# Four of eight bias additions on GpSimd moved from the end of step 1 to the beginnings of steps 2 to 5

## What was changed

The four additions for tiles 2, 3, 6 and 7 leave the end of GpSimd's step 1. One of them stands in each of steps 2 to 5, behind the low part of the first half of the outputs (`output_low(0)`) and ahead of the normalisation. An addition now waits until VectorE has added the output of the pair before to the same tile. VectorE waits for the first four additions ahead of the first output in step 2, and for each later one ahead of the output that follows it on that tile. The first batch keeps all eight in step 0.

```diff
--- before.py
+++ after.py
@@ -448,6 +448,10 @@
                         pool.tensor_tensor(acc[:, b % 2, t], acc[:, b % 2, t], bias_row[:], ALU.add) \
                             .then_inc(bias_added, 1)
 
+                def add_bias(t):
+                    pool.wait_ge(out_added, T * (o - 1) + t + 1)
+                    pool.tensor_tensor(acc[:, b % 2, t], acc[:, b % 2, t], bias_row[:], ALU.add).then_inc(bias_added, 1)
+
                 if j == LAST_PAIR:
                     output_low(0)
                     normalise_weights(0)
@@ -456,6 +460,8 @@
                     return
                 if out_proj:
                     output_low(0)
+                if b > 0 and 2 <= k <= 5:
+                    add_bias((2, 3, 6, 7)[k - 2])
                 if attend:
                     normalise_weights(0)
                 if n < PAIRS:
@@ -481,9 +487,6 @@
                     inverse_root(tops_of_step(n), top_ready, scaled_in(n), root_ready)
                 if attend:
                     weights_low(1, 1)
-                if k == 1 and proj and b > 0:
-                    add_biases(2)
-                    add_biases(3)
 
             run_steps(pool, step)
 
@@ -976,7 +979,9 @@
                     parity = pair // PAIRS % 2
                     dve.wait_ge(out_done, T * pair + t + 1)
                     if kp == 2 and t == 0:
-                        dve.wait_ge(bias_added, T * bp + T)
+                        dve.wait_ge(bias_added, T * bp + (T if bp == 0 else 4))
+                    if bp > 0 and (kp, t) in ((2, 2), (3, 3), (4, 6), (5, 7)):
+                        dve.wait_ge(bias_added, T * bp + 3 + kp)
                     if pair < PAIRS and t == 0:
                         dve.wait_ge(unit_o_ready, 2 * pair + 2)
                     if kp == 6 and bp < B and t in (4, 5, 6):
```

## The program it belongs to

```python
# x: (8, 1024, 512); 16 heads of 64; all float32
def reference(x, ...):
    xn = layernorm(x)
    Q, K, V = (xn @ W + b for W, b in ((Wq, bq), (Wk, bk), (Wv, bv)))    # per head
    scores = where(|i - j| <= 64, Q @ K.T, 0.0)                          # outside of the band 0, not -inf
    attention = softmax(scores) @ V
    ffn = per-channel small network of xn, with Win, W1, W2, Wout        # + bout
    return x + attention @ Wo + bo + ffn
```

## Where the time went without the edit

| | before |
|---|---|
| median of 3 runs | 1937.52 us (1933.26 to 1938.97) |
| the profiled execution: its time, its span | 1936.3 us, 1934.6 us |
| TensorE busy | 1838.0 us (95%) |
| GpSimd busy | 1592.3 us (82%) |
| VectorE busy | 1546.8 us (80%) |
| ScalarE busy | 1511.5 us (78%) |
| chain that ended last | PE 35%, POOL 35%, ACT 13%, issue 8%, DVE 6%, DMA 2% |

### Profiler output for the unedited kernel

How to read it: one execution, slowest core, us unless ns; L and a number is a source line. 1 busy time by engine, 2 the same in 40 slices (tenths; PEclk the granted TensorE clock), 3 DMA queues, 4 the chain that set the end, 5 groups by cost and what they waited for, 6 DMA issues and landing times.

```text
span 1934.6 us, 41951 instructions
## 1 busy us (share of the span) xinstructions
PE 1838.0 (95%) x13699; PEld 966.5 (50%) x13699; DVE 1546.8 (80%) x4207; ACT 1511.5 (78%) x4089; POOL 1592.3 (82%) x2248
## 2 busy tenths in 40 slices
PE   7889899999999999999999999999999999999996
PEld 4444455455554555455554455555455455554553
DVE  5889878887788877798777887788777897778776
ACT  4989887787787787887787887877787887778774
POOL 3788778987888977988879887898968987889874
PEclk8999999999999999999999999999999999999998
DMA  5578557776688666876659776787657866577666
GB/s 156 132 172 177 123 124 164 174 135 121 120 189 159 138 125 116 190 151 134 136 108 197 153 136 124 135 196 140 135 107 157 192 127 136 115 158 144 137 128 138
DMA packets 745593, 280.56 MB, mean 145 GB/s; under 512 B 682504, under 2 KB 694816, under 8 KB 745376
## 3 DMA queue, kind: packets, MB, share of 16 engines
q1 hardware_dynamic: 745328, 277.87, 69.4%
q10 hardware_dynamic: 48, 0.01, 0.0%
HBM read 84.84 MB, written 25.17 MB: 57 GB/s over the span
## 4 chain that ended last, share of the span: by engine, by line
PE 35%; POOL 35%; ACT 13%; issue 8%; DVE 6%; DMA 2%; SPq 0%; POOLq 0%; DVEq 0%; ACTq 0%
PE ps L1255 19%; POOL probs L426 17%; POOL p_lo L441 13%; PE ps L1270 6%; ACT probs L579 6%; PE ps L1305 3%; PE ps L1241 3%; DVE probs L939 2%; POOL acc L448 2%; POOL oT_lo L433 2%; PE ps L1280 1%; DMA pT_lo<-p_lo 1%; ACT o_sum L654 1%; PE ps L1292 1%; ACT oT_hi L650 1%
## 5 line engine op out<-in xcount | busy, mean ns | idle before, releaser
L1255 PE MATMUL ps<-xT_hi,w_split 128*128 128x512 f16 x3072 | 974.0, 382 | 16.6 <-DVE row_max L939 7.2
L441 POOL TENSOR_TENSOR p_lo<-probs,p_hi 128x256 f16<-128x256 f32 x1008 | 713.4, 708 | 76.5 <-POOL p_lo L441 0.4
L426 POOL TENSOR_SCALAR probs<-probs,inv_l,neg_e 128x256 f32<-128x256 f32 x1016 | 626.5, 632 | 118.3 <-DVE neg_e L958 118.0
L579 ACT ACTIVATE probs<-probs,neg_max 128x256 f32<-128x256 f32 x1024 | 505.8, 498 | 139.6 <-DVE neg_max L946 139.6
L1255 PE MATMUL ps<-xT_lo,w_split 128*128 128x512 f16 x1536 | 585.5, 381 | 0.0
L1255 PEld LDWEIGHTS ps<-xT_hi,w_split 128*128 128x128 f16 x3072 | 301.1, 98 | 400.0 <-issue 32.6
L939 DVE CUSTOM_DVE_ANT_0 probs<-ps,mask,unit_s 128x256 f32<-128x256 f32 x1024 | 432.9, 477 | 43.5 <-PE ps L1241 28.9
L986 DVE SCALAR_TENSOR_TENSOR acc<-ps,unit_o,acc 128x512 f32<-128x512 f32 x512 | 356.5, 738 | 19.0 <-PE ps L1270 18.7
L642 ACT ACTIVATE p_hi<-probs 128x1024 f16<-128x1024 f32 x256 | 267.8, 1053 | 64.0 <-POOL probs L426 63.5
L1270 PE MATMUL ps<-wo_split,oT_hi 128*128 128x512 f16 x1024 | 306.6, 381 | 9.4 <-DVE qT_lo L1028 4.2
L433 POOL TENSOR_TENSOR oT_lo<-o_sum,oT_hi 128x512 f16<-128x512 f32 x128 | 152.5, 1191 | 117.4 <-ACT o_sum L654 116.9
(11 more groups left out here) (117 smaller groups left out, 2351.6 us busy)
## 6 DMA issues: line engine op xcount, KB each, us to landing
w_split<-w_kept SPq DMA_DIRECT2D x168, 256.0 KB, 3.1
acc<-in_L_attn_x SPq DMA_DIRECT2D x14, 1024.0 KB, 7.4
out_x<-acc SPq DMA_DIRECT2D x14, 1024.0 KB, 5.8
wo_split<-wo_kept SPq DMA_DIRECT2D x56, 256.0 KB, 2.9
w_kept<-w_split SPq DMA_DIRECT2D x24, 256.0 KB, 3.1
pT_hi<-p_hi SPq DMA_TRANSPOSE x256, 3.2
pT_lo<-p_lo SPq DMA_TRANSPOSE x256, 3.3
acc<-in_L_attn_x SPq DMA_DIRECT2D x4, 512.0 KB, 5.7
```

Source lines behind the costliest of these rows:

```text
L426: pool.tensor_scalar(probs[:, h, t], probs[:, h, t], inv_l[:, c:c + 1], neg_e[:, c:c + 1], ALU.mult, ALU.add).then_inc(normed, 1)
L441: pool.tensor_tensor(p_split[lo][:, h, t], probs[:, h, t], p_split[hi][:, h, t], ALU.subtract).then_inc(p_lo, 1)
L579: act.activation(probs[:, h, t], probs[:, h, t], ACT.Exp, bias=neg_max[:, c:c + 1], accum_out=row_sum[:, c:c + 1])
L1255: last = pe.matmul(dst[:], w[wp][:, i, c], xT[xp][:, c, half * LINE:half * LINE + LINE], start=(c == 0 and a == 0), stop=(c == KC - 1 and ...
```

## A guess before measuring

TensorE was taken to bound the kernel (1838.0 of 1934.6 us busy); 1.5 to 2 us back in step 2 minus some 0.4 in steps 3 to 5, over seven batches, gave 9 us: 1929 us, range 1916 to 1942.

## Timing with the edit

About level: a run takes 0.42% less time than it did.

The kernel after takes 1930.2 us (median of 5 runs, 1927.95 to 1933.0) against 1937.1 us before (now also 5 runs, the three of the table before among them): a ratio of 0.9958 with a 95% interval of 0.9946 to 0.9971, so 6.9 us faster. The prediction was 1929 us.

The account below looks back on a forecast made before the run.

Parts of the forecast that it names:

- That GpSimd's queue held step 2: Step 2 and start of step 3: GpSimd, running behind without a gap, causes 3.7 us of TensorE idle time a batch.
- How much step 2 would give: Step 2's normalisation starts at about 803.2 instead of 804.37; 1.5 to 2 of 3.7 us a batch come back.
- That the additions fit into the 1.70 us that GpSimd idled ahead of the normalisation in steps 3 to 5: Behind the first output split in steps 3 to 5, each 1.24 us addition fits GpSimd's idle 1.70 us.
- a risk of some 0.5 us a step: Steps 2 to 5: stretched VectorE denominator operations may delay neg_e some 0.5 us each; some 0.4 us lost in steps 3 to 5.
- the sum: Step 2's gain minus the loss in steps 3 to 5: about 1.3 us a batch, seven batches, 9 us.
- The rival that would have made it slower: Steps 2 to 5: additions delay neg_e by their full 1.24 us, GpSimd passes half on; about 1944 us; chance of slower 0.19.

## Afterwards

### Why the prediction was right, and where its terms were off

**The main cause.** Before, the four additions (4.96 us) at the end of GpSimd's step 1 made the first normalisation of step 2 late. They held it in two ways: by GpSimd's own queue (the additions, then the output split, the low part of half of the outputs), and by stretching the small VectorE operations row_s and neg_e, the last of which releases the normalisation. With them moved it starts 2.47 us sooner, counted from the start of step 1's output split (30.52 against 32.99 us, mean of seven batches), and 7 x 2.47 = 17.3 us is what that could bring. The additions' new places take 3 x 0.37 x 7 = 7.8 us back in steps 3 to 5 (their 0.37 in step 2 is in the 2.47 already), which leaves 9.5; measured were 6.9 us (ratio 0.9958, 0.9946 to 0.9971, which holds 5.6 to 10.5 us), and the traces' seven batches are 8.6 us shorter.

**That GpSimd's queue held step 2: right.** With all four additions put at the beginning of step 2, where the output split no longer waits for them but the normalisation does, the kernel took 1938.8 us, as slow as before: taking them out of step 1 is worth nothing by itself. In that kernel neg_e was ready 1.2 us ahead of the normalisation in every batch, so only the queue held it. With nothing in place of the four it took 1916.8 us. One reading was too wide: of the 4.0 us that ScalarE waited for normalisations, 2.8 ended at 806.63 us, ahead of the stretch from 808 to 836 us that the prediction put them in.

**How much step 2 would give: named right, sized too small.** The prediction had the normalisation of step 2 about 1.2 us sooner and 1.5 to 2 us a batch back. It came 2.47 us sooner, and steps 1 and 2 together shortened by 2.25 us. GpSimd's queue alone left room for 4.96 - 1.24 = 3.7 us. The prediction's new start, 803.2 us in place of 804.37, is about where neg_e ended in the trace before:

```profile
802.33 0.95 DVE L958 SCALAR_TENSOR_TENSOR neg_e<-e,inv_l 128x8 f32<-128x8 f32 x1
803.22 1.15 POOL L433 TENSOR_TENSOR oT_lo<-o_sum,oT_hi 128x512 f16<-128x512 f32 x1
804.37 5.88 POOL L426 TENSOR_SCALAR probs<-probs,inv_l,neg_e 128x256 f32<-128x256 f32 x8
```

What neg_e would gain itself, it counted only as "a little". But row_s had taken 1.13 us there and neg_e 0.95, each 0.17 where nothing stretches it, so 1.7 us more were to be had by these two alone; in that batch the normalisation came 2.75 us sooner. In four of seven batches the queue had ended last, in three neg_e, by at most 0.5 us, so both limits had to move, and both did: in the mean row_s fell from 1.13 to 0.17 us, neg_e from 0.81 to 0.17.

**That the additions fit into the 1.70 us that GpSimd idled ahead of the normalisation in steps 3 to 5: wrong as a reason, since they are not free there.** Their time fits, their effect on VectorE doesn't. The prediction saw this as a risk of some 0.5 us a step and priced it at 0.4 us a batch, less than one such step. It was 0.37 us a step, and where GpSimd carries the loop from step to step it passed on whole: steps 4 and 5 both went from 27.68 to 28.07 and 28.11 us, 0.85 us a batch over steps 3 to 5. Left out altogether, the four additions gave 13.4 us more than the change did (1916.8 against 1930.2 us), so two thirds of the 20 us on offer were given back; by the traces' seven batches alone it was half, 9.5 of 18.1 us. Also the operation that was hit was another: not row_s but neg_max, just ahead of the denominators, which took 0.59 to 1.21 us beside all 28 additions.

**Why the sum held.** The gain in step 2 and the loss in steps 3 to 5 were about too small by half a microsecond a batch, with opposite signs: +2.25 - 0.85 = 1.4 us in steps 1 to 5 where 1.3 was predicted. The predicted 1929 us are close to the measured 1930.2 by this cancellation, which is luck, and not because each term was right.

**The rival that would have made it slower** (1944 us) supposed neg_e later by up to 1.24 us in each step and half passed on. It was 0.37 us, but all of it passed on; the mechanism is real and its size was too small to win.

**The lock between VectorE and GpSimd.** In the traces these small VectorE operations end with a GpSimd operation that was under way: neg_max and row_s (one input, up to 1.21 us instead of 0.17) and row_l and neg_e (two inputs, up to 1.18 and 0.96 us). The additions aren't alone in this: beside an output split row_l took 1.12 us in seven places of the kernel after, and beside GpSimd's subtractions for p_lo neg_max took up to 0.62. Those that don't wait are the reciprocal between them (0.20 us throughout) and the masking of the scores out of PSUM (0.48 us beside the additions). The Trainium skill, page "SBUF — State Buffer", section "Who interferes with whom", has one pair of ports that the two engines share under an exclusive lock, which VectorE needs for a `tensor_scalar` in a two-port mode or, against a GpSimd operation that reads SBUF, for two inputs in SBUF: the second to issue fully blocks until the first ends. This case's traces agree beside the additions, with neg_max ending at 828.29 us beside an addition that ended at 828.26. Beside GpSimd's normalisations they don't: neg_max stays at 0.17 to 0.20 us there, which no run here explains.

**What stays open.** No GpSimd operation was found that has the additions' length and leaves VectorE alone: scalar operations of 4.08 us in step 1 gave 1931.9 us, but row_s still took 0.98 us there in the mean. Part of the stretching came from the output split behind them, which was left in place. So how much of the late normalisation in step 2 would remain without stretching was not measured; the end of the output split (32.88 of 32.99 us) bounds what stretching added to that start at 0.1 us, but not what it did to ScalarE by way of neg_max. Of the 13.4 us between the times with the additions in steps 2 to 5 and without them, the seven batches show 9.5; in the profiled executions 2.9 of the rest arise ahead of the second batch, where both kernels are the same, so the additions' cost is better put at 9.5 to 10.4 us (28 x 0.37). Other places for them were not tried; the only other idle time in GpSimd's steps 3 to 5 is about 0.45 us ahead of the next output split, where it waits for ScalarE's o_sum.

### What to carry to other kernels

Idle time of an engine is only free if what is put there also leaves the engine alone that ends that idle time: look at what VectorE runs in GpSimd's gap, and count from the end of the inserted operation (here 0.84 us to the next normalisation), not from the sum of busy times. In the same gap an operation of 0.62 us cost nothing, one of 1.05 us 0.14 us a step and one of 1.27 us 0.37. And when a load is spread to remove a backlog, price it by leaving it out altogether once; that shows both what is on offer (20 us) and what the new places take back (10 to 13).

### What the runs showed of the hardware

- GpSimd's `tensor_scalar` with two constants on 512 float32 columns took 0.62 us, half of the 1.27 us of a `tensor_tensor` addition of the same shape; on 1024 columns 1.02 to 1.05 us.
- VectorE operations on 4 to 8 columns took up to 1.2 us instead of 0.17 beside a GpSimd addition or output split (each reads two tensors), and up to 0.6 and 1.0 us beside its scalar operations on 512 and 1024 columns. They ended with the GpSimd operation each time. A few columns do not make an operation cheap there.
